# Graph layer with 8 attention heads: destination rows split once into three bf16 parts, and a quarter of the messages multiplied on GpSimd

## What was changed

After the table is stored, GpSimd loads its columns 8 to 272 in seven chunks, splits each number into three bf16 parts whose sum is the f32 value, and stores them in a new table of 3 x 264 columns for each node. SyncE waits for that table and loads spans from it. The one-hot matrix is kept in bf16, and TensorE forms each product as three bf16 products that add up in PSUM. Of the eight message tiles of a group GpSimd multiplies the last two, between its gathers; the multiply of group g-2 stands ahead of the gathers of group g. Some buffers move to make room.

```diff
-        spans = low[:, 2592:2592 + T * TW].rearrange("p (t w) -> p t w", t=T)
+        spans = low[:, 2592:2592 + T * PARTS * SPREAD // 2].bitcast(BF16).rearrange("p (t k w) -> p t k w", t=T, k=PARTS)
-        edge_turned = attr_all.rearrange("p (b t e) -> p b t e", b=2, t=T)
+        edge_turned = turned_hot
+        table_parts = nc.dram_tensor("table_parts", (NPAD, PARTS, SPREAD), BF16, kind="Internal").ap()
@@ edge_pe, spread
-                    ins = mm(ps[:, i, 0:TW], edge_turned[:, par, k, :], spans[:, k, :], start=True, stop=True)
+                    for part in range(PARTS):
+                        ins = mm(ps[:, i, H:TW], edge_turned[:, par, k, :], spans[:, k, part, :], start=part == 0, stop=part == PARTS - 1)
@@ edge_pe, step
                 sums(g, j, 1, range(4, 6))
+                pe.wait_ge(pool_msg, g + 1)
                 sum_tiles(j % 2, j, range(6, 8)).then_inc(node_ready, 1)
@@ edge_dve, messages
-                x = src_rows(l, b)[:, 4 * half:4 * half + 4, :]
+                n = 2 if half else 4
+                x = src_rows(l, b)[:, 4 * half:4 * half + n, :]
@@ SyncE, edge_tables
                     sp.wait_ge(adj_stored[0], ADJ_STORED)
+                    for b in range(2):
+                        sp.wait_ge(parts_stored[b], 16 * ((NCH + 1 - b) // 2))
-                        sp.dma_start(spans[:, k, :], tables[0][bass.ds(node, P), :]).then_inc(span_landed[q], 16)
+                        sp.dma_start(spans[:, k, :, :], table_parts[bass.ds(node, P), :, :]).then_inc(span_landed[q], 16)
@@ GpSimd
+            def split_table():
+
+                def load(i):
+                    lo, n = CHUNKS[i]
+                    nc.gpsimd.dma_start(whole_rows[i % 2][:, 0:n // P, :], tables[0][lo:lo + n, 8:TW].rearrange("(k p) w -> p k w", p=P)
+                                        ).then_inc(whole_landed[i % 2], 16)
+
+                load(0)
+                load(1)
+                for i, (lo, n) in enumerate(CHUNKS):
+                    nk, b = n // P, i % 2
+                    wait_alone(pool, whole_landed[b], 16 * (i // 2 + 1))
+                    if i > 1:
+                        wait_alone(pool, parts_stored[b], 16 * (i // 2))
+                    x, rest, to = whole_rows[b][:, 0:nk, :], rest_rows[:, 0:nk, :], part_rows[b][:, 0:nk, :, :]
+                    splitting.then(nc.gpsimd.tensor_copy(to[:, :, 0, :], x))
+                    splitting.then(nc.gpsimd.tensor_tensor(rest, x, to[:, :, 0, :], ALU.subtract))
+                    splitting.then(nc.gpsimd.tensor_copy(to[:, :, 1, :], rest))
+                    splitting.then(nc.gpsimd.tensor_tensor(to[:, :, 2, :], rest, to[:, :, 1, :], ALU.subtract))
+                    nc.gpsimd.dma_start(table_parts[lo:lo + n, :, :].rearrange("(k p) c w -> p k c w", p=P), to).then_inc(parts_stored[b], 16)
+                    if i + 2 < NCH:
+                        load(i + 2)
...
+            def edge_messages(g):
+
+                wait_alone(pool, ex_ready, g + 1)
+                x = src_rows(0, g % SUM_BUFS)[:, 6:8, :]
+                z = x[:, :, 8:TW].rearrange("p t (h d) -> p t h d", h=8)[:, :, :, 1:HEAD]
+                nc.gpsimd.tensor_tensor(z, z, x[:, :, 0:8].unsqueeze(3).broadcast_to([P, 2, 8, D // 8]), ALU.mult).then_inc(pool_msg, 1)
+
@@ GpSimd, layer 0
+                if l == 0:
+                    split_table()
...
                         nc.gpsimd.memset(acc[:, :, :], 0.0).then_inc(acc_cleared, 1)
+                        edge_messages(0)
+                        edge_messages(1)
                     if g >= SUM_BUFS:
                         wait_alone(pool, rows_free, ag + g - SUM_BUFS + 1)
+                    if l == 0 and g >= SUM_BUFS:
+                        edge_messages(g - 2)
```

More of the change, by code:

```diff
@@ L78 @@
 HEAD = D // 8 + 1
+SPREAD = 8 * HEAD
 TABLES_ASIDE = 16 * 4
@@ L196, in gnn_program @@
         edge_sums = low[:, 2 * T * P:2 * T * P + 2 * (9 + D)].rearrange("p (b d) -> p b d", b=2)
-        spans = low[:, 2592:2592 + T * TW].rearrange("p (t w) -> p t w", t=T)
-        enc = low[:, 4768:4768 + 4 * 8 * HEAD].rearrange("p (b t d) -> p b t d", b=2, t=2)
+        spans = low[:, 2592:2592 + T * PARTS * SPREAD // 2].bitcast(BF16).rearrange("p (t k w) -> p t k w", t=T, k=PARTS)
+        enc = norm[:, 2112:2112 + 4 * SPREAD].rearrange("p (b t d) -> p b t d", b=2, t=2)
         prod = norm[:, 0:4 * 8 * HEAD].rearrange("p (b t d) -> p b t d", b=2, t=2)
-        attr = norm[0:4 * PARTS * PARTS, 1280:1280 + T * P].bitcast(BF16).rearrange("p (b e) -> p b e", b=2)
+        attr = norm[0:4 * PARTS * PARTS, 1056:1056 + T * P].bitcast(BF16).rearrange("p (b e) -> p b e", b=2)
         early = acc[:, :, :].rearrange("p f n -> p (f n)")
@@ L206, in gnn_program @@
         turned_hot = attr_all[:, 0:T * P].bitcast(BF16).rearrange("p (b t e) -> p b t e", b=2, t=T)
+        edge_turned = turned_hot
+        whole_rows = [rows[:, b * 4 * SPREAD:(b + 1) * 4 * SPREAD].rearrange("p (k w) -> p k w", k=4) for b in range(2)]
+        rest_rows = rows[:, 8 * SPREAD:12 * SPREAD].rearrange("p (k w) -> p k w", k=4)
+        part_rows = [rows[:, (12 + 6 * b) * SPREAD:(18 + 6 * b) * SPREAD].bitcast(BF16).rearrange("p (k c w) -> p k c w", k=4, c=PARTS)
+                     for b in range(2)]
         gat_hot = [attr_all[:, T * P:2 * T * P].rearrange("p (t n) -> p t n", t=T),
@@ L308, in gnn_program @@
         h_ready = sem("h_ready")
+        whole_landed = [sem("whole_landed0"), sem("whole_landed1")]
+        parts_stored = [sem("parts_stored0"), sem("parts_stored1")]
         prod_ready = sem("prod_ready")
@@ L323, in gnn_program @@
         msg_ready = sem("msg_ready")
+        pool_msg = sem("pool_msg")
         split_step = sem("split_step")
@@ L1270, in messages @@
                     dve.wait_ge(ex_ready, g + 1)
-                x = src_rows(l, b)[:, 4 * half:4 * half + 4, :]
+                n = 2 if half else 4
+                x = src_rows(l, b)[:, 4 * half:4 * half + n, :]
                 z = x[:, :, H:TW].rearrange("p t (h d) -> p t h d", h=H)[:, :, :, 1:HEAD]
-                V.tensor_tensor(z, z, x[:, :, 0:H].unsqueeze(3).broadcast_to([P, 4, H, D // H]), ALU.mult).then_inc(msg_ready, 1)
+                V.tensor_tensor(z, z, x[:, :, 0:H].unsqueeze(3).broadcast_to([P, n, H, D // H]), ALU.mult).then_inc(msg_ready, 1)
             def rescale_node(g, par):
@@ L1947, in split_rows @@
                     nc.gpsimd.tensor_tensor(to[2], x, to[1], ALU.subtract).then_inc(parts_ready, 1)
+            def split_table():
[18 more added lines that the diff above has]
+                        load(i + 2)
+                for b in range(2):
+                    wait_alone(pool, parts_stored[b], 16 * ((NCH + 1 - b) // 2))
             def split_scores(l):
@@ L1993, in _ @@
                             wait_alone(pool, src_landed[par], LANDED_BEFORE[l] + g // SUM_BUFS * 16 * T + 16 * (k + 1))
+                if l == 0:
+                    edge_messages(NG - 2)
+                    edge_messages(NG - 1)
         @block.tensor
```

## What the kernel has to compute

```python
h = (x @ W.T).reshape(n, 8, 32)
h_src, h_dst = h[src], h[dst]
alpha = einsum('ehd,hd->eh', h_src, a_src) + einsum('ehd,hd->eh', h_dst, a_dst)
enc = relu(edge_attr @ edge_W.T + edge_b).reshape(-1, 8, 32)
alpha = alpha + sum(enc * h_dst, axis=-1)
alpha = where(alpha >= 0, alpha, 0.2 * alpha)
ex = exp(alpha - segment_max(alpha, dst)[dst])
out = segment_sum(h_src * (ex / segment_sum(ex, dst)[dst])[..., None], dst) + bias
x = layernorm(x + out)
```

## Baseline

| what | value |
|---|---|
| median of 3 runs | 3628.51 us |
| profiled execution: its time, its span | 3627.34 us, 3625.6 us |
| busy over the span: PE, DVE, ACT, POOL | 2896.6, 1961.9, 1219.3, 1616.4 us |
| 500 to 800 us, busy of 300 us: PE, DVE, ACT, POOL | 255.06, 255.56, 146.83, 175.08 us |
| 500 to 800 us: granted clock, DMA share, traffic | 0.91, 0.68, 191 GB/s |
| VectorE multiplies messages (L1273), 128x1024 f32, twice a group | 1218 ns each |
| chain of waits from 500 to 600 us, largest shares | SPq L1853 29.8%, issue 23.4%, SPq L1854 23.1%, SPq L1859 11.1% |

### One profiled run, no edit

The page is one execution under the profiler, slowest core; times in us unless marked ns, Lnnn a source line. Parts: engine busy times, 40 slices in busy tenths (PEclk is TensorE's granted clock), DMA queues, the critical chain, the costliest instruction groups (busy, mean ns, idle before and its releaser), DMA issues.

```text
span 3625.6 us, 52011 instructions
## 1 busy us (share of the span) xinstructions
PE 2896.6 (80%) x13356; PEld 1788.3 (49%) x13357; DVE 1961.9 (54%) x4699; ACT 1219.3 (34%) x3128; POOL 1616.4 (45%) x1472
## 2 busy tenths in 40 slices
PE   6887888888869999999998998576666647666666
PEld 4444555555535556555555455444444435444443
DVE  7997888888863000000007002476666657666666
ACT  3663444544512001001002001544444344444433
POOL 5993555556504004004002100477777347777730
PEclk8997999999979999999997999788888768888876
DMA  6436666666601321321320331345445234445411
GB/s 209 128 120 155 194 190 192 188 194 190 193 6 63 102 88 55 102 84 58 102 78 1 102 102 49 102 133 140 139 137 141 71 96 134 140 136 138 142 50 37
DMA packets 235553, 424.48 MB, mean 117 GB/s; under 512 B 50586, under 2 KB 151887, under 8 KB 235133
## 3 DMA queue, kind: packets, MB, share of 16 engines
q1 hardware_dynamic: 174717, 248.25, 22.6%
q0 software_dynamic: 60544, 173.03, 17.6%
HBM read 381.52 MB, written 39.62 MB: 116 GB/s over the span
## 4 chain that ended last, share of the span: by engine, by line
PE 41%; POOL 16%; DVE 14%; issue 12%; SPq 9%; DMA 4%; ACT 2%; DVEq 1%; ACTq 0%; POOLq 0%
PE ps L720 24%; POOL rows L1988 16%; SPq L1853 3%; DVE norm L1397 3%; PE ps L931 3%; SPq L1854 3%; PE ps L911 2%; PE ps L604 2%; PE ps L583 2%; PE ps L881 2%; PE ps L873 2%; DVE inv L1629 2%; DMA rows<-table,src_idx 1%; DVE spread L1387 1%; SPq L1859 1%
## 5 line engine op out<-in xcount | busy, mean ns | idle before, releaser
L1988 POOL DMA_INDIRECT rows<-table,src_idx x1248 | 1392.0, 1115 | 586.3 <-issue 364.3
L720 PE MATMUL ps<-rows,rT 128*128 128x448 f16 (+1 forms) x3200 | 816.5, 342 | 16.4 <-DMA rows<-adjacency 16.4
L720 PE MATMUL ps<-rows,spread 128*128 128x448 f16 (+1 forms) x1600 | 546.6, 342 | 0.0
L720 PEld LDWEIGHTS ps<-rows,rT 128*128 128x128 bf16 x3200 | 312.0, 98 | 277.5 <-issue 24.6
L1944 POOL CAST rT<-rows 128x1024 bf16<-128x1024 f32 (+1 forms) x28 | 27.1, 969 | 854.8 <-ACT rows L1176 854.8
L1413 DVE TENSOR_TENSOR rows<-ps,norm 128x896 f32<-128x896 f32 (+1 forms) x24 | 24.7, 1027 | 673.4 <-PE ps L720 673.4
L583 PE MATMUL ps<-rT,spread 128*128 128x272 f32 x832 | 255.0, 432 | 88.7 <-DVE norm L1220 49.2
L777 PE MATMUL ps<-rows,w_roots 128*128 128x260 f32 x832 | 289.4, 508 | 38.3 <-DVE rows L1528 38.0
L777 PE MATMUL ps<-rows,spread 128*128 128x260 f32 x832 | 258.6, 464 | 49.0 <-DVE rows L1528 48.6
L1528 DVE TENSOR_TENSOR rows<-rows,ps 128x1024 f32<-128x1024 f32 x208 | 251.2, 1208 | 10.8 <-ACT rows L1061 9.1
L604 PE MATMUL ps<-rows,rT 128*128 128x272 f32 x832 | 254.0, 456 | 1.6 <-DVE rows L1273 1.5
(11 more groups left out here) (259 smaller groups left out, 4466.6 us busy)
## 6 DMA issues: line engine op xcount, KB each, us to landing
rows<-adjacency SPq DMA_DIRECT2D x140, 560.0 KB, 3.6
rT<-table SPq DMA_DIRECT2D x416, 136.0 KB, 2.6
spread<-in_tiles SPq DMA_DIRECT2D x104, 256.0 KB, 3.7
rows<-table,src_idx POOLq DMA_INDIRECT x1248
w_table<-in_tiles SPq DMA_DIRECT2D x52, 256.0 KB
adjacency<-rT SPq DMA_DIRECT2D x4, 2800.0 KB, 11.0
adjacency<-acc SPq DMA_DIRECT2D x3, 2800.0 KB, 10.9
pens<-pen_rows SPq DMA_DIRECT2D x156, 48.1 KB
```

What stands on the lines that cost most here:

```text
L720: ins = mm(chunk_ps[c % 2][:, f, 0:width], xp[k][:, t, f * P:(f + 1) * P], ring[c][q][:, i, :], start=t == 0 and k == 0, stop=t == ROWS - ...
L1988: pool.indirect_dma_start(src_rows(l, par)[:, k, :], None, tables[l][:, :], bass.IndirectOffsetOnAxis(ap=src_idx[:, g * T + k:g * T + k + ...
```

## Forecast, written ahead of the run

The prediction took SyncE's queue to bound the attention stage, and VectorE's key building to be the chain before it. Sum: 3,628.5 + 8 (key delay) - 1 (mid-stage) - 3 (stage end) = 3,632.5 us; predicted 3,632, range 3,613 to 3,662.

## On the chip

Change in run time: +0.94%.

The kernel after takes 3663.2 us (median of 6 runs, 3660.04 to 3664.79) against 3627.6 us for the kernel before on the same chip (3625.41 to 3634.31). The ratio is 1.0094, with a 95% interval of 1.0081 to 1.0107: slower by 0.9%, or 35.6 us. The forecast was 3,632 us, range 3,613 to 3,662, with "slower" at 0.35.

What follows compares the result with a forecast made beforehand.

Steps and rivals of the forecast that it cites:

- The pace of the attention stage: Edge-attention stage, about 272 to 1,010 us: SyncE's queue sets the pace, 14.0 us per group again, 1 us gained mid-stage.
- The cost ahead of the stage: Before the attention stage: about 40 us of GpSimd splitting beside VectorE's key building pushes the stage back 8 us.
- The order of the split: Before the attention stage: splitting should end before VectorE's keys do, and the 32 gathers behind it just in time.
- The end of the stage: End of the attention stage: about 3 us gained, where no loads are left to wait for.
- 25 tiles of 1,056 columns: Before the attention stage: the amount GpSimd was said to split during key building, about 40 us of work.
- the bf16 products: Attention stage: six bf16 products replace four f32 records (two tiles), roughly 1.5 us less TensorE work per group.
- The key term: Before the attention stage: the 8 us delay taken for split operations on GpSimd holding VectorE's key building.

## Looking back

### Why the prediction was right in its direction and wrong in its size

**The pace of the attention stage: right.** The prediction said that the stage is paced by SyncE's queue, which reads a node number and issues a load for each tile, and that shorter TensorE and VectorE steps would give nothing back. The period was 14.06 us a group before and is 14.05 us after, with loads of 198 KB in place of 136 KB. Between 500 and 900 us the queue waited for nothing but 0.2 us in the kernel before. With four small loads per group left out, the period falls to 13.07 us in the kernel before and to 12.12 us in the kernel after. So the change does save 0.95 us a group, and the queue hides all of it.

**The cost ahead of the stage: the mechanism right, the size off by four.** This term is the step that failed. The prediction saw that a running GpSimd operation holds VectorE, and counted some 40 us of split work on GpSimd while VectorE builds the keys, which is the chain there. But it took only 8 us of that as delay. It is 33 us: VectorE's last key ends at 300.91 us instead of 267.75. This is the main cause of the measured outcome: with the splitting alone put into the kernel before, the kernel took 3661.55 us (+34.3), and with the change whole but for the split's 28 arithmetic operations it took 3631.6 us (+4.3), against +35.6 for the change.

**Why 8 us was too small.** The prediction gave no working for the 8 us. It set two rows side by side, a gather that GpSimd needs 7.71 us for in that stretch instead of 0.95, and a VectorE one-hot that a memset on GpSimd held, and counted as delay only the split operations that run over. The measured rows say otherwise. With the split running, GpSimd's elementwise operations of 128x1056 follow one another and a subtraction takes 2.2 us, while VectorE gets one key of 0.36 us in between two of them. Seven keys take 9.89 us instead of 2.63. A gather fares the other way: it is held off by key after key. In the kernel before, one that starts at 88.90 us ends at 96.61 us, 0.2 us after VectorE has begun its next two-input operation (96.41). The one-hot of 0.75 us that took 5.05 us beside a 5.65 us memset, which the prediction quoted, was the row to size this term by: VectorE lost all that was left of the memset. With 42 us of split operations that gives up to 42 us. About 4 us of them fell into 4.45 us in which VectorE waited for TensorE, as it also did in the kernel before (4.44 us); the rest of the way down to 33 is not worked out row by row.

**The order of the split: right in part.** The prediction expected the splitting to end before the keys do. It does, at 116.6 us, but the 32 gathers behind it, which it expected just in time, end at 314.2 us, after the keys. That cost less than 1 us: the stage's first index load comes 4 us behind the last key in both kernels, and the fourth 34.0 us behind it before and 34.8 us after.

**The end of the stage: wrong sign, small.** The prediction took 3 us of gain where no loads are left to wait for. From the last key to the first reciprocal behind the stage the kernel before needs 755.9 us, the kernel after 759.1 and the kernel without the split's arithmetic 759.0, so 3 us are lost there. But the kernel with the split alone, whose work in the stage is that of the kernel before, needs 762.9 us. Cut into three parts, it looks as follows.

| us | before | after | without the split's arithmetic | split alone |
|---|---|---|---|---|
| last key to the fourth index load | 34.0 | 34.8 | 34.3 | 35.3 |
| 48 turns of SyncE's queue | 674.7 | 674.2 | 674.2 | 678.9 |
| last index load to the reciprocal | 47.2 | 50.1 | 50.5 | 48.6 |

The kernel with the split alone loses most in the queue's turns, the two with the whole change lose 3 us behind the last index load. About 1.1 us of these are seen in the rows: VectorE's first multiply for the last group but one takes 2.32 us instead of 1.22 beside GpSimd's message multiply, and TensorE waits for it. The other 2 us, and the turns of the split alone, stay open.

**Two slips with little effect.** The prediction's text has "25 tiles of 1,056 columns"; it is 25 tiles of 264 columns, in chunks of up to four tiles, which is what its 40 us stand on (44 us were measured, two of them waits). And the bf16 products save 1.1 us a group, not 1.5: 131.9 us instead of 170.1 between 500 and 1,000 us.

**The range and the chances.** The forecast of 3,632 us lay 4 us above the time before and the kernel came out 35.6 us above it, so only the sign was right, and that with 0.35 on "slower" against 0.40 on "within 0.2%". The measured 3663.2 us lies 1 us above the end of the range, 3,662 us. The key term was given little room; the range should have reached to the full 42 us of split work.

### What to carry to other kernels

Before work is moved to GpSimd, look at what VectorE does at that time: where VectorE is the chain, with operations like these keys, every elementwise microsecond on GpSimd can cost VectorE nearly the same (here 33 us for 42), however well GpSimd's own time is hidden. Before a stage's arithmetic is shortened, add up what its DMA-issuing queue needs per turn; when that sum equals the turn, as here at 14.05 us, only fewer or cheaper issues help. And a slowed gather is no measure of how a plain operation on the same engine will fare.

### What the runs showed of the hardware that was not expected

- GpSimd's elementwise operations and its gathers fare differently beside VectorE's keys, operations with one f16 input of 128x900: with the keys running, a 128x1056 subtract kept its 2.2 us and seven keys took 9.89 us instead of 2.63, but a gather took 7.71 us instead of 0.95, and one held on for 51.41 us.
- A VectorE multiply with two inputs from on-chip memory can be held too. In the kernel before all 104 of the message multiplies took 1.21 to 1.26 us; in the kernel after several took 1.4 to 1.9 us, and late in the stage one took 2.32 us, beside a 1.06 us message multiply on GpSimd. TensorE waited for it (timeline of VectorE, of GpSimd, and of TensorE, in the kernel after):

```profile
1041.63 2.32 DVE L1285 TENSOR_TENSOR rows<-rows 128x1024 f32<-128x1024 f32 x1
```

```profile
1041.80 1.06 POOL L2006 TENSOR_TENSOR rows<-rows 128x512 f32<-128x512 f32 x1
```

```profile
1044.10 3.76 PE L614 MATMUL ps<-rows,rT 128*128 128x272 f32 x8 [2.48 <-DVE rows L1285]
```

  The Trainium skill, page "GPSIMD Engine Reference", section "Key points", says that GpSimd shares its SBUF (on-chip memory) interfaces with VectorE and contends there with VectorE instructions that have two inputs in SBUF. The first two rows agree: 1.10 us longer beside 1.06 us.
- Span loads of 1.46 times the bytes cost SyncE the same issue time, 8.88 against 8.89 us for eight.
- TensorE waits more in the kernel after, and its granted clock between 500 and 900 us is lower (0.87 against 0.91). The f32 sums (L614, L604 before), which the change leaves alone, took 479 ns instead of 456. Part of what the bf16 products saved was lost there, while SyncE's queue set the pace.
